# Four blocks of attention and feed-forward: gates read from device memory half a loop earlier, and seven low weight pieces on another engine

### Which function is being tuned?

```python
def _L0_ffn_ref(hidden_states, router_weight, expert_bias, w1, w2, sw1, sw2):
    E, K, H, F = (64, 6, 128, 64)
    ...
    scores = jax.nn.sigmoid(logits)
    _, top_idx = jax.lax.top_k(scores + expert_bias[None, :], K)
    top_scores = jnp.take_along_axis(scores, top_idx, axis=1)
    probs = top_scores / (jnp.sum(top_scores, axis=-1, keepdims=True) + 1e-20)
    ...
    hmid = jax.nn.gelu(jnp.einsum('ech,ehf->ecf', xs, w1), approximate=True)
    y = jnp.einsum('ecf,efh->ech', hmid, w2).reshape(E * CAP, h)
    pair_w = jnp.where(valid, probs.reshape(-1)[order], 0.0)
    ...
    shared = jax.nn.gelu(x @ sw1.T, approximate=True) @ sw2.T
    return (out + shared).reshape(b, s, h)
```

### Which lines change?

The gates of the first half are stored to device memory early (step 4), and its last sixteen steps (18 to 33) read them from there through the ring, as the second half does; their sixteen products with `spread64` go. The store of the second half's gates stays where it was. These steps now write gelu's result back to the PSUM bank, and use four banks in place of two. Seven of the low weight pieces are made on VectorE, at steps 10, 12, 13, 19, 20, 21 and 22, and the others on GpSimd at other steps.

```diff
-        gates_dram = nc.dram_tensor("gates_dram", (E0, 512), F32).ap()
+        gates_dram = nc.dram_tensor("gates_dram", (E0, B * T), F32).ap()
...
+        GATED1, FROM1 = STEPS1 - SHARED1, 16
...
-        POS1 = 29
+        POS1, ROWS1 = 29, 4
...
-        LOWAT1 = {1: 3, 3: 4, 5: 5, 7: 6, 9: 7, 10: 8, 12: 9, 16: 10, 17: 11, 18: 12, 22: 13, 23: 14, 25: 15, 27: 16}
-        NEED1, NEED2 = {0: 1, 9: 4, 18: 10, 27: 15}, {0: 2, 9: 7, 18: 13, 27: 17}
+        LOWAT1 = {1: 3, 3: 4, 5: 5, 7: 6, 10: 10, 13: 11, 16: 12}
+        LOWDVE1 = {10: 7, 12: 8, 13: 9, 19: 13, 20: 14, 21: 15, 22: 16}
+        NEED1, NEED2 = {0: 1, 9: 4}, {0: 2, 9: 7, 18: 10}
+        NEEDDVE1, NEEDDVE2 = {18: 3, 27: 5}, {27: 7}
...
-            return 6 + i % 2 if i < STEPS1 else 4 + i % 4
+            return 6 + i % 2 if i < FROM1 + SHARED1 else 4 + i % 4
...
-            sp.wait_ge(sig["gT_set"], 2)
-            sp.dma_start(gates_dram[:], gates_rows[0:E0, :]).then_inc(sig["gates_stored"], 16)
-            sp.wait_ge(sig["gates_stored"], 16)
-            half = STEPS1 - SHARED1
-
-            sp.wait_ge(sig["mG"], half)
-            for n in range(half):
-
-                if n >= NG:
-                    sp.wait_ge(sig["hg"], half + n - NG + 1)
+            for n in range(FROM1, 2 * GATED1):
+                hf, g = divmod(n, GATED1)
+                t = slice(hf * HALF, (hf + 1) * HALF)
+                if n in (FROM1, GATED1):
+                    sp.wait_ge(sig["gT_set"], hf + 2)
+                    sp.dma_start(gates_dram[:, t], gates_rows[0:E0, :]).then_inc(sig["gates_stored"], 16)
+                    sp.wait_ge(sig["gates_stored"], 16 * (hf + 1))
+
+                if n == FROM1:
+                    sp.wait_ge(sig["mG"], FROM1)
+                if n >= FROM1 + NG:
+                    sp.wait_ge(sig["hg"], n - NG + 1)
                 for j in range(2):
-                    row = gates_dram[2 * n + j:2 * n + j + 1, :]
+                    row = gates_dram[2 * g + j:2 * g + j + 1, t]
                     sp.dma_start(Gs[j * HID0:(j + 1) * HID0, n % NG, :], row.broadcast_to([HID0, HALF]))\
                         .then_inc(gates_in[n % NG], 16)
...
-                        if 2 <= i < STEPS1 + 2:
+                        if 2 <= i < FROM1 + SHARED1 + 2:
                             pe.wait_ge(sig["h1"], i - 1)
-                        if STEPS1 + 2 <= i:
+                        if FROM1 + SHARED1 + 2 <= i:
                             pe.wait_ge(sig["h1"], i - 3) if shared1(i - 4) else pe.wait_ge(sig["hg"], gated1(i - 4))
...
-                        if hf == 0 and not shared1(i):
+                        if not shared1(i) and gated1(i) <= FROM1:
...
-                    kept = i >= STEPS1 and not shared1(i)
+                    kept = gated1(i) > FROM1 and not shared1(i)
...
+            def low_weights(n):
+
+                j, a, z = LOW1[n]
+                pk, hi = (("moe0a", w1hi), ("moe0b", w2hi))[j]
+                k = [q for q in range(len(CUT1) - 1) if CUT1[q] <= a < CUT1[q + 1]][0]
+                dve.wait_ge(sig["w_hi"], HIGH1.index((j, k)) + 1)
+                a = slice(a * P, z * P)
+                tt(low[pk][:, a], ctx_in[pk][:, a], hi[:, a].bitcast(F32), ALU.subtract).then_inc(sig["w_lo_dve"], 1)
+
+            def gates_rows_out(hf):
+                dve.wait_ge(sig["ggT_mm"], hf + 1)
+                if hf:
+                    dve.wait_ge(sig["gates_stored"], 16)
+                cp(gates_rows[0:E0, :], PS[0:E0, GT1[hf], :]).then_inc(sig["gT_set"], 1)
...
-                        if i < STEPS1:
+                        if gated1(i) <= FROM1:
                             dve.wait_ge(sig["mG"], gated1(i))
                             mid, gate = H1[:, i % 2, :], PS[:, 4 + i % 2, :]
                         else:
-                            n = i - STEPS1 - SHARED1
-                            dve.wait_ge(gates_in[n % NG], 32 * (n // NG + 1))
+                            n = gated1(i) - 1
+                            dve.wait_ge(gates_in[n % NG], 32 * ((n - FROM1) // NG + 1))
                             mid, gate = PS[:, abank1(i), :], Gs[:, n % NG, :]
                         tt(Hg[:, i % 2, :], mid, gate, ALU.mult).then_inc(sig["hg"], 1)
...
+                    if i in LOWDVE1:
+                        low_weights(LOWDVE1[i])
+                    if i == ROWS1:
+                        gates_rows_out(0)
                     if i == POS1 + 3:
-                        gates_out(1)
+                        gates_rows_out(1)
```

More of the change, by code:

```diff
@@ L243, in flamingo_blocks @@
         names = """un_set unT_mm consts ranks_set r1_one gain_set spread_set gates_stored ints_cast dve_step pool_step
-            ln_var ln_rstd ln_h ln_T hT hT_lo w_hi w_lo h_hi h_lo out_ready resid
+            ln_var ln_rstd ln_h ln_T hT hT_lo w_hi w_lo w_lo_dve h_hi h_lo out_ready resid
             k0_mm k0_sub k0_exp k0_soft kv0_mm kvb_set q0_mm q0_sub q0_exp q0_soft q0T_mm q0T_set kvo_mm
@@ L794, in values24 @@
                 if s == 4:
-                    pe.wait_ge(sig["gT_set"], 2)
+                    pe.wait_ge(sig["gT_set"], 3)
                 for b in range(B):
@@ L871, in experts1 @@
                             pe.wait_ge(sig["w_lo"], NEED1[m])
+                        if hf == 0 and m in NEEDDVE1:
+                            pe.wait_ge(sig["w_lo_dve"], NEEDDVE1[m])
                         if m == 0:
@@ L875, in experts1 @@
                         if i == QT1:
-                            pe.wait_ge(sig["gT_set"], 1)
+                            pe.wait_ge(sig["gT_set"], 2)
                             queries0_transpose(2, 0, 0)
@@ L932, in experts1 @@
                             pe.wait_ge(sig["w_lo"], NEED2[m])
+                        if hf == 0 and m in NEEDDVE2:
+                            pe.wait_ge(sig["w_lo_dve"], NEEDDVE2[m])
                         pe.wait_ge(sig["h_lo"], v + 1)
@@ L1940, in gates_out @@
                 dve.wait_ge(sig["ggT_mm"], hf + 1)
-                if hf:
-                    cp(gates_rows[0:E0, :], PS[0:E0, GT1[hf], :]).then_inc(sig["gT_set"], 1)
-                    return
                 g = gT[:, hf * HALF:(hf + 1) * HALF]
```

### Where does the old version spend its time?

How to read it: one execution, slowest core, us unless ns; L and a number is a source line. 1 busy time by engine, 2 the same in 40 slices (tenths; PEclk the granted TensorE clock), 3 DMA queues, 4 the chain that set the end, 5 groups by cost and what they waited for, 6 DMA issues and landing times.

```text
span 482.0 us, 7195 instructions
## 1 busy us (share of the span) xinstructions
PE 409.8 (85%) x2322; PEld 311.0 (65%) x2322; DVE 312.8 (65%) x863; ACT 261.1 (54%) x586; POOL 253.4 (53%) x273
## 2 busy tenths in 40 slices
PE   3777998899989869976699997788868999598797
PEld 2666786578767535555587886444445898366686
DVE  4877646575888467986655675686757202679853
ACT  1566665756667649746455553155514685344451
POOL 1354889887789939835876560254410000276720
PEclk9797999999999999998769999999987999989999
DMA  8600000004445363000000000300400000000001
GB/s 345 291 1 0 1 1 1 1 0 122 153 152 170 115 222 128 1 1 1 0 1 1 1 1 1 120 1 1 157 20 1 0 2 1 0 0 2 0 1 44
DMA packets 7396, 24.88 MB, mean 52 GB/s; under 512 B 1408, under 2 KB 2048, under 8 KB 6464
## 3 DMA queue, kind: packets, MB, share of 16 engines
q1 hardware_dynamic: 7360, 24.43, 14.0%
HBM read 23.77 MB, written 0.66 MB: 51 GB/s over the span
## 4 chain that ended last, share of the span: by engine, by line
PE 45%; POOL 22%; DVE 18%; issue 9%; ACT 4%; DMA 1%; POOLq 0%; ACTq 0%; DVEq 0%
POOL rounded_scores L560 7%; PE banks L959 5%; POOL rounded_probsT L560 4%; POOL pair L560 3%; PE banks L1126 3%; POOL scores L506 2%; DVE smax L2046 2%; PE banks L1200 2%; DVE ln_h L1762 2%; PE banks L966 2%; PE banks L1208 2%; PE banks L1041 2%; DVE ln_stats L1746 2%; PE banks L861 1%; PE banks L1283 1%
## 5 line engine op out<-in xcount | busy, mean ns | idle before, releaser
L481 POOL TENSOR_TENSOR ln_rstd<-ln_var_eps,half_neg 128x2 f32<-128x2 f32 x32 | 22.6, 707 | 111.6 <-DVE ln_var_eps L1751 111.0
L1496 ACT ACTIVATE scores<-scores 128x512 f32<-128x512 f32 x48 | 30.3, 631 | 52.8 <-DVE scores L2047 28.7
L560 POOL TENSOR_TENSOR rounded_scores<-scores,rounded_probsT 128x512 fp32r<-128x512 f32 x32 | 43.0, 1343 | 7.8 <-ACT rounded_probsT L1590 7.6
L506 POOL TENSOR_TENSOR scores<-scores 128x192 f32<-128x192 f32 x62 | 37.0, 596 | 18.0 <-ACT scores L1639 10.9
L1639 ACT ACTIVATE scores<-banks,gates_tok 128x192 f32<-128x192 f32 x78 | 29.4, 420 | 29.1 <-PE banks L1043 19.8
L966 PEld LDWEIGHTS banks<-in_first,scores 128*128 128x128 f32 x192 | 23.5, 143 | 30.6 <-issue 17.2
L1977 DVE TENSOR_TENSOR scores<-region,banks 128x512 f32<-128x512 f32 x32 | 21.9, 685 | 25.0 <-ACT region L1582 13.6
L1590 ACT CAST rounded_probsT<-scores 128x512 fp32r<-128x512 f32 x48 | 29.6, 617 | 13.7 <-DVE scores L1977 13.4
L602 POOL TENSOR_TENSOR scores<-scores,smax 128x512 f32<-128x512 f32 x16 | 16.8, 1048 | 35.9 <-DVE smax L2044 35.9
L1779 DVE SCALAR_TENSOR_TENSOR in_first<-banks,tanh_gain,in_first 128x256 f32<-128x256 f32 x32 | 15.2, 474 | 31.1 <-PE banks L1235 24.3
L966 PE MATMUL banks<-in_first,scores 128*128 128x128 f32 x192 | 29.7, 278 | 6.5 <-ACT scores L1496 5.1
(11 more groups left out here) (311 smaller groups left out, 1212.7 us busy)
## 6 DMA issues: line engine op xcount, KB each, us to landing
region<-gates_dram SPq DMA_DIRECT2D x64, 128.0 KB, 2.9
in_moe0a<-p_moe0a SPq DMA_DIRECT2D x1, 2176.0 KB, 12.1
in_moe0b<-p_moe0b SPq DMA_DIRECT2D x1, 2176.0 KB, 16.9
w_high<-p_mixw SPq DMA_DIRECT2D x1, 2048.0 KB, 7.8
in_moe0b<-p_moe2b SPq DMA_DIRECT2D x1, 2048.0 KB, 7.5
in_moe0a<-p_moe2a SPq DMA_DIRECT2D x1, 2048.0 KB, 8.0
w_high<-p_gqa SPq DMA_DIRECT2D x1, 1408.0 KB, 6.0
in_first<-p_first SPq DMA_DIRECT2D x1, 1228.0 KB, 5.5
```

The lines of the kernel that those rows point to most:

```text
L506: tt(sumP3, a, Z3[:, n % RING3, :], ALU.add).then_inc(sig["z_sum"], 1)
L560: tt(E_lo[i % 4], mid[:, i % 2, :], E_hi[i % 4].bitcast(F32), ALU.subtract).then_inc(sig["h_lo"], 1)
L1496: A(S[:, i % 6, :], S[:, i % 6, :], ACT.Exp, scale=1.0 if s == 4 else SCALE[s])\
```

### How fast was the old version?

| | |
|---|---|
| median of 3 runs | 484.72 us |
| the profiled execution's own time | 483.83 us |
| its span in the profile | 482.0 us |
| TensorE busy | 409.8 us (85%) |
| VectorE busy | 312.8 us (65%) |
| ScalarE busy | 261.1 us (54%) |
| GpSimd busy | 253.4 us (53%) |
| mean granted TensorE clock | 0.947 of full speed |

### What did the forecast say?

The prediction took GpSimd as the fullest engine after step 16, with TensorE full between 62 and 75 us. Gains of 0.5 + 1.5 + 2 + 1 less 1 us gave 4.0 us, so 484.7 - 4.0 = 480.7 us, between 476.0 and 485.5.

### Faster or slower?

Change in run time: +1.0%.

The changed kernel takes 489.79 us (median of 19 executions, 486.04 to 492.06) where the kernel before, run beside it, takes 485.44 us (median of 19). The ratio is 1.0102 with a 95% interval of 1.0084 to 1.0120: the change costs about 4.9 us. The profiled execution took 489.27 us, its span is 487.1 us. In what follows, gains and losses of kernels are taken from such ratios, each against executions of the kernel before beside it.

The account below looks back on a forecast made before the run.

Parts of the forecast that it names:

- GpSimd's relief between 90 and 103 us: Expert loop, 90 to 103 us: GpSimd, busy 12.84 of 13.00 us, sheds work; VectorE comes next with 10.58; gain 2 us.
- One reason given for it: Between 90 and 103 us VectorE gets one of the pieces and may have to wait within its selection chain.
- one product of 0.23 us in each of steps 28 to 33: Steps 28 to 33: TensorE loses a gate product of 0.23 us a step, for a gain of 1 us.
- the stretch from 62 to 75 us: TensorE is busy for all 13.00 us and its gate products of steps 10 to 17 stay; gain only 0.5 us.
- that from 75 to 90 us: GpSimd is busy 11.74 of 15.00 us, ScalarE not far behind with 10.30; gain 1.5 us.
- the fullest engine: Expert loop after step 16: GpSimd is the fullest engine, making the low half of the state and low weight pieces.
- the first gate transfer: Step 18: it can start only once the sixteenth product has read the tile under the ring; charged 1 us.
- the rival that the forecast named: Step 18: VectorE waits the full 4.70 us a second time, gains shrink to about 2.5 us; kernel takes 487 us.
- Its second half: Same rival: VectorE's added pieces and GpSimd's work slow each other, so gains shrink to about 2.5 us.

### Why was the prediction wrong?

The forecast was 480.7 us, 4.0 us faster; measured were 489.79 us, 1.02% slower than before, outside the range of 476.0 to 485.5. The cause is that TensorE, which takes its products in a fixed order, is held up behind VectorE in two places that the change brought in or made worse.

The main one is the place of one group of products. The products that count the positions of the second half's chosen experts stand ahead of the up products of step 29 and need VectorE's selection of step 27. The kernel before did not wait there. In the changed kernel TensorE is further ahead of VectorE, reaches them early and waits 3.37 us, with the up products of step 29 held behind them; its clock then is at 1.2 GHz. With these products moved behind those of step 29 and nothing else, the changed kernel took 485.22 us, a ratio to before of 1.0010 (0.9988 to 1.0032) in place of 1.0102: 4.5 us less. The same move in the kernel before gained nothing (485.33 us beside 484.85), so it undoes a cost of the change.

The second is the new copy of the gate rows at step 4, whose source TensorE wants back. With the copy on ScalarE at step 2 and nothing else, the changed kernel took 485.59 us, a ratio of 1.0025 (0.9994 to 1.0056): 3.7 us less. With both edits it took 482.72 us, 0.9962 (0.9937 to 0.9986). So the position products are worth 4.5 us with the copy in place and 3.1 us without it, the copy 3.7 us and 2.3 us. That the position products are the larger of the two is what the medians say; the intervals of the two single edits overlap, so it is not shown beyond the noise.

Point by point:

- The forecast put GpSimd's relief between 90 and 103 us at 2 us. The size was right in the traces: the steps from 22 to 28 took 15.12 us before and 13.15 us after, and with the pieces moved and nothing else they gained 1.9 us. One reason given for it was not: none of VectorE's pieces falls there, the last one starts at 88.64 us. In the time the gain did not last, as the moved pieces alone measured 484.76 us beside 485.08, nothing beyond the noise.
- It let TensorE shed one product of 0.23 us in each of steps 28 to 33, for 1 us. This is the step that failed. That stretch lost 3.9 us. The forecast took a busy engine for one that is held up by its own work; it is held up by the order of its work. Between the gate products of steps 28 and 30 VectorE took 4.44 us before and 7.59 after, 3.15 us more: 2.14 us of waiting for the gelu of step 29, and 1.0 us because its product of 128x256 took 1.40 us and not 0.42. What follows TensorE's wait is also slower by its clock: the position products and the three up products took 3.16 us (101.20 to 104.36), and at the spacing of the higher level (0.83 us to the first up product, as in the kernel before, and three times 0.23) would take an estimated 1.5. Then, at step 32, TensorE waits 2.13 us for the gates and the clock falls again.
- It put 0.5 us on the stretch from 62 to 75 us and 1.5 us on that from 75 to 90 us. These 2.0 us did not come: the lag, by which VectorE starts a step's gate product later than in the kernel before, grew by 0.7 us from step 10 to 16 and shrank by 0.65 from 16 to 22. GpSimd was not the fullest engine there, as the forecast had it from step 16 on: between 75 and 90 us TensorE was busy for 12.58 us and GpSimd for 11.74. The pieces cost VectorE 8.3 us in sum, while GpSimd's busy time fell by 6.9 us (253.4 to 246.5); VectorE is busy for 13.29 of 15.00 us between 75 and 90 us where it had been for 7.54.
- It charged 1 us for the first gate transfer, and 4.70 us at worst. It cost nothing that the trace shows: the transfers began to be issued at 75.94 us and took 3.0 us (the median of those issued between 70 and 90 us), and VectorE, which had normalisations to do, took the gates at 80.32 us with no idle time. This was also the heart of the rival that the forecast named, so the rival's time (487 us) was near by luck, and its reason wrong. Its second half, that the added pieces and GpSimd's work slow each other, is seen in single rows but not in the time: the pieces alone took 484.76 us beside 485.08.
- Left out altogether, and so put at nothing: the copy of the gate rows at step 4. It is a VectorE operation of 0.68 us, but TensorE's transposes of step 6 need the bank that it reads, and waited 1.81 us for it. The lag grew by 1.0 us between steps 2 and 10, and in the trace with the position products moved alone, where the wait was 1.96 us, by 2.6 us. With the copy on ScalarE that growth is gone (0.0 us).

The two parts of the change meet in the main cause. With the gate part alone (488.0 us, +0.57%) TensorE waited 2.63 us for a low weight piece ahead of that place, and so did not wait at it. With the pieces alone (484.76 us, -0.11%) it did wait there, but 1.10 us, and its clock stayed up. With both the wait was 3.37 us, and the loss 1.02%.

With both edits, the position products later and the copy on ScalarE, the kernel was 0.38% faster than before, some 1.8 us. So about half of the 4.0 us that the forecast saw in the change was there, once the two waits were out of the way.

What stays open: the copy on ScalarE took 3.7 us off the changed kernel, and the traces of these two kernels account for 1.0 us of it. Its executions spread from 482.67 to 489.29 us, and only a slow one (487.46 us) was profiled, in which the wait for the selection still has its full 3.38 us. Nor is it shown what makes the 2.8 us of the gate part alone: the profiled execution of that kernel took 485.65 us, nearly its fastest, lags only 1.05 us between steps 2 and 36, and loses nothing between steps 2 and 10, where TensorE waits 0.66 us for the copy. It does show TensorE waiting longer than before for a low weight piece (2.63 against 1.42 us) and for the gates (2.18 against 0.47 us). Transfers and more steps in flight were not tried by themselves.

### What carries over to other kernels?

When an engine is relieved, look at what stands first in the in-order queues of the others just behind the relieved stretch: a product that needs a late result, placed ahead of work that everybody waits for, is harmless only as long as its engine arrives late. An added copy out of a buffer is priced by who wants the buffer next, not by its own duration. And change parts that look independent one at a time: here one cost 0.57%, the other nothing, and both 1.02%, and moving one group of products and one copy turned that into a gain of 0.38%.

### What did the runs show of the hardware?

**TensorE's clock can fall after short waits.** In the changed kernel it fell to the lower level after waits of 3.37 us and of 2.13 us, in the kernel before after one of 1.42 us; the same products then start 0.43 us apart and not 0.23. The part of the Trainium skill titled "TensorE: Matmul & The Clock Gate" (Part 1) says that the gate knows two levels, 1.2 and 2.4 GHz; the spacings here agree. Not each wait does it. After the 1.02 us for the selection the clock fell in one kernel (0.86 between 96 and 104 us) and not in the one with both edits (1.00). After the 1.42 us for the low weight piece it fell in the kernel before (0.83 between 96 and 104 us) and stayed up in that kernel with the position products moved (1.00), although the two have the same code up to there.

**VectorE beside GpSimd.** The same low weight piece of 384 columns took 0.54 us when it began ahead of a GpSimd operation, and 1.67 us when it began just after one. From the changed kernel's timelines, VectorE and then GpSimd:

```profile
84.33 1.67 DVE L1963 TENSOR_TENSOR rounded_in_moe0a<-in_moe0a,rounded_w_high 128x384 fp32r<-128x384 f32 x1
...
88.64 0.54 DVE L1963 TENSOR_TENSOR rounded_in_moe0b<-in_moe0b,rounded_w_high 128x384 fp32r<-128x384 f32 x1
```

```profile
84.29 1.29 POOL L565 TENSOR_TENSOR pair<-scores,pair 128x512 fp32r<-128x512 f32 x1 [1.27 <-ACT pair L1599]
...
88.68 1.66 POOL L565 TENSOR_TENSOR rounded_scores<-scores,rounded_probsT 128x512 fp32r<-128x512 f32 x1
```

The second GpSimd operation, which began 0.04 us after VectorE's, took 1.66 us and not 1.29: in these rows whoever comes second pays. The Trainium skill, "SBUF — State Buffer", section "Who interferes with whom", has it that a VectorE instruction with two inputs in SBUF and a GpSimd instruction that reads SBUF exclude each other, and that the order of issue decides who blocks. These rows agree. An operation on four columns is slow beside GpSimd too: it took 0.16 us in the changed kernel with the position products moved, and 1.23 us in the changed kernel, where it began 0.10 us after a GpSimd operation (and 1.20 us in the kernel before, so this one is no cost of the change). Such a wait moves with the phase of the two engines, and stood here in the chain from the selection to the gates: the product of 128x256 took 1.40 us where it began 0.16 us after a GpSimd operation, and 0.42 us in the kernel before, where it began 0.06 us ahead of one.
